# Two-block MetaFormer: each image's halves on the partitions, image by image, and VectorE centring in two norms of image 0

**Profile.** The page is one execution under the profiler, slowest core; times in us unless marked ns, Lnnn a source line. Parts: engine busy times, 40 slices in busy tenths (PEclk is TensorE's granted clock), DMA queues, the critical chain, the costliest instruction groups (busy, mean ns, idle before and its releaser), DMA issues.

```text
span 237.8 us, 3765 instructions; the slowest of 8 cores (233.6 to 237.8 us)
## 1 busy us (share of the span) xinstructions
PE 209.1 (88%) x1239; PEld 100.2 (42%) x1239; DVE 146.0 (61%) x352; ACT 128.3 (54%) x187; POOL 116.9 (49%) x95
## 2 busy tenths in 40 slices
PE   7964888989999797899999999999999599999581
PEld 3943652434423322344343344342456433444270
DVE  1693879894655996246567454547549413757765
ACT  2572278976634971646646535578434355745160
POOL 6550022068677166573957796748626941000042
PEclk9995589999999999999999999999999979999955
DMA  6930000083997000899913620000000000000015
GB/s 145 287 111 4 0 0 1 5 214 100 148 247 157 0 0 19 190 225 255 206 59 77 156 80 0 0 0 4 0 3 3 0 0 0 0 3 0 1 68 204
DMA packets 10547, 17.66 MB, mean 74 GB/s; under 512 B 1200, under 2 KB 10272, under 8 KB 10528
## 3 DMA queue, kind: packets, MB, share of 16 engines
q1 hardware_dynamic: 10384, 17.29, 29.7%
q10 hardware_dynamic: 144, 0.13, 0.2%
HBM read 15.61 MB, written 1.81 MB: 73 GB/s over the span
## 4 chain that ended last, share of the span: by engine, by line
PE 61%; DVE 22%; DMA 5%; POOL 5%; issue 5%; ACT 1%; SPq 0%; DVEq 0%; ACTq 0%; POOLq 0%
PE up L945 19%; PE bank_O L954 15%; PE bank_T L868 6%; PE bank_O L1024 5%; PE bank_N L876 3%; PE bank_O L971 3%; DVE norm_tok L1122 3%; POOL rstd L692 3%; DMA weight_bcast<-cw_scratch 2%; DVE var_sum L1104 2%; DMA const_early<-early 2%; DVE weighted L1226 1%; PE bank_O L868 1%; PE bank_N L999 1%; POOL x L701 1%
## 5 line engine op out<-in xcount | busy, mean ns | idle before, releaser
L701 POOL TENSOR_TENSOR x<-x,weighted 128x448 f32<-128x448 f32 x56 | 63.7, 1139 | 35.0 <-DVE weighted L1226 30.8
L812 ACT ACTIVATE gelu<-up,w_first 128x896 f32<-128x896 f32 x56 | 54.6, 1003 | 39.1 <-PE up L945 24.0
L692 POOL TENSOR_TENSOR rstd<-var_sum,minus_half 112x8 f32<-112x8 f32 x23 | 37.6, 1640 | 40.2 <-DVE var_sum L1104 40.2
L945 PE MATMUL up<-norm,w_first 64*128 64x448 f32 x224 | 52.9, 573 | 2.4 <-ACT gelu L812 1.7
L954 PE MATMUL bank_O<-gelu,w_more 128*64 128x448 f32 x224 | 50.5, 555 | 2.6 <-DVE weighted L1226 1.2
L1226 DVE SCALAR_TENSOR_TENSOR weighted<-bank_O,w_first,weight_bcast 128x448 f32<-128x448 f32 x56 | 37.6, 681 | 21.3 <-PE bank_O L954 17.9
L1104 DVE TENSOR_REDUCE var_sum<-square 112x8 f32<-112x520 f32 x28 | 19.2, 693 | 22.5 <-ACT square L736 22.2
L945 PEld LDWEIGHTS up<-norm,w_first 64*128 64x128 f32 x224 | 18.5, 185 | 26.0 <-issue 23.6
L954 PEld LDWEIGHTS bank_O<-gelu,w_more 128*64 128x64 f32 x224 | 12.8, 135 | 32.9 <-issue 32.4
L712 POOL TENSOR_TENSOR x<-x,x_in 128x448 f32<-128x448 f32 x3 | 4.0, 1338 | 33.1 <-DVE x_in L1312 33.1
L868 PE MATMUL bank_T<-const_early,x 128*112 128x128 f32 x120 | 17.6, 292 | 2.7 <-DVE x L1155 2.6
(11 more groups left out here) (162 smaller groups left out, 227.9 us busy)
## 6 DMA issues: line engine op xcount, KB each, us to landing
weight_bcast<-cw_scratch SPq DMA_DIRECT2D x54, 224.0 KB, 6.5
x_in<-x SPq DMA_DIRECT2D x7, 224.0 KB, 6.0
out<-x SPq DMA_DIRECT2D x7, 224.0 KB, 2.1
w_more<-more SPq DMA_DIRECT2D x1, 626.5 KB, 10.2
w_first<-weights SPq DMA_DIRECT2D x1, 596.0 KB, 9.2
const_late<-late SPq DMA_DIRECT2D x1, 228.5 KB, 7.5
const_early<-early ACTq DMA_DIRECT2D x1, 128.0 KB, 3.9
cw_scratch<-cw_rows SPq DMA_DIRECT2D x1, 112.0 KB, 2.2
```

The lines of the kernel that those rows point to most:

```text
L692: pool.tensor_tensor(RS[:, layer - 1, k, :], VS[:, layer - 1, k, :], HALF_NEG[0:TL, :], ALU.pow).then_inc(s_rs, 1)
L701: pool.tensor_tensor(chunk(X2, k), chunk(X2 if e else X1, k), TMP[:, slot(TMP_RING, "mulw", k, e), :], ALU.add).then_inc(s_acc, 1)
L812: act.activation(G[:, n % G_RING, :, :], Z[BANK[stage]][:, :, 0:T], func, bias=bias[:, e:e + 1]).then_inc(s_free[BANK[stage]], 1)
L945: last = pe.matmul(Z[BANK[stage]][:, i, 0:T], w[h, e, :], src[h, k * T:(k + 1) * T], start=True, stop=True)
```

**Old kernel.**

| | before |
|---|---|
| time, median of 3 runs | 238.49 us (238.2 to 238.72) |
| span of the profiled execution, slowest core | 237.8 us (cores from 233.6 to 237.8) |
| mean granted TensorE clock of that core | 0.938 |
| PE busy | 209.1 us (88%), 1239 matmuls |
| VectorE (DVE) busy | 146.0 us (61%), 352 instructions |
| ScalarE (ACT) busy | 128.3 us (54%), 187 instructions |
| GpSimd (POOL) busy | 116.9 us (49%), 95 instructions |
| chain that ended last | PE 61%, DVE 22%, DMA 5%, POOL 5%, issue 5% |

**Task.**

```python
x = x + _L0_conv_ref(_ln_c(x), L0_conv_W)        # norm 1; one gate per image and channel,
                                                 # from the mean of the normed image
t = _to_tokens(x)
t = t + _L0_ffn_ref(_ln_t(t), ...)               # norm 2; 8 experts, all computed, top 2 weighted
x = _from_tokens(t, x)
x = x + _L1_conv_ref(_ln_c(x), ...)              # norm 3; 1x5 and 5x1 convolutions, dilation 1 and 2
t = _to_tokens(x)
t = t + _L1_ffn_ref(_ln_t(t), ...)               # norm 4; see below
x = _from_tokens(t, x)

def _L1_ffn_ref(x, attention_mask, wr, br, w1, b1, w2, b2):
    weights = (jnp.einsum('bsd,do->bso', x, wr) + br)[..., 0]
    k = max(1, int(CAPACITY * s))
    kk = k - 1 if k > 1 else 1
    _, idx = jax.lax.top_k(weights, k)           # per image: half of its 3136 tokens, less one
    sel_idx = idx[:, :kk]
    sel = jnp.take_along_axis(x, sel_idx[:, :, None], axis=1)
    h = jax.nn.gelu(jnp.einsum('bkd,dh->bkh', sel, w1) + b1)
    y = jnp.einsum('bkh,hd->bkd', h, w2) + b2
    y = y * jnp.take_along_axis(weights, sel_idx, axis=1)[..., None]
    processed = jnp.zeros_like(x).at[batch_idx, sel_idx].set(y)
    return processed + x
```

**Change tried.** The halves of the partitions now hold the top and the bottom half of one image, so each image has four chunks of its own (three of 448 columns and one of 224; the small one is the first of image 0 and the last of image 1), and the chunks of image 0 go ahead of those of image 1. The gate of image 0 needs only its own four chunks. Each image has its own routing selection, eight steps each. The routing weight is spread over the channels by a product (`wspread`) and read by ScalarE (`wread`), GpSimd multiplies and adds (`wmul`, `wadd`), and the mask decides in a predicated copy (`pick`); the mask is spread with float16 products (`mspread`). The first norm has no Newton steps; all square roots are powers on GpSimd. In norms 3 and 4 of image 0, PE transposes only and VectorE takes the mean off (`cen`). The order of all stages and the PSUM bank of each are written out in one list. Cut to its core:

```diff
-ROWS = 8
-T = ROWS * W
-CHUNKS = PIX // T
+HALVES = 2
+SIDE = PIX // HALVES
+QUARTERS = 4
+CHUNKS = IMG * QUARTERS
+ROWS_OF = (4, 8, 8, 8, 8, 8, 8, 4)
+ROW_AT = (0, 4, 12, 20, 0, 8, 16, 24)
+SIDES = [range(0, 1), range(1, 4), range(4, 8)]
...
+STAGES = """
...
+columns 1 @3; wspread 4 @1; columns_read 1; wread 4; ranks 0 @2; count 1 2 @0; decide 1 2; select 1 3; fgelu 6 0; fup 5 1
...
+1; decide 1 7; mspread 3 @5; fgelu 7
+0; hits 1; out 0; wmul 5; wmul 6; fgelu 7 1; ranks 1 @0; out 1; pick 2; wadd 5; out 2; mask 1; fdown 7 @4; mspread 4 @0;
+pick 3; out 3; mspread 5 @5; pick 4; out 4; wspread 7 @1; pick 5; mspread 7 @0; mspread 6 @3; wadd 6; out 5; ffn 7; pick 6;
+out 6; wread 7; wmul 7; wadd 7; pick 7; out 7
...
-                        if (layer, k) in DVE_CENTRED:
+                        if ("cen", layer, k) in STAGED:
                             last = pe.transpose(to, src, ident)
                         else:
                             last = pe.matmul(to, src, col["center"], start=True, stop=True)
...
+                elif name == "cen":
                     layer, k = piece
+                    read = per_token(k, "tc", layer, k)
                     full(dve, "tc", layer, k)
+                    link(dve.tensor_reduce(MEAN[:, 0:groups(k)], read, AX.X, ALU.add))
+                    dve.scalar_tensor_tensor(read, MEAN[:, 0:groups(k)].unsqueeze(2).to_broadcast([TL, groups(k), C]), -1.0 / C, read,
+                                             ALU.mult, ALU.add).then_inc(s_centred, 1)
...
+                elif name == "wspread":
+                    for i, h in enumerate(HALF):
+                        one = col["route"][h, TRIES * i:TRIES * i + 1].to_broadcast([C, C])
+                        last = pe.matmul(wide(k, *stage)[h, :], one, chunk(XH4, k)[h, :], start=True, stop=True)
...
+                elif name == "mspread":
+                    pe.wait_ge(s_mask, place("mask", IMAGE[k]) + 1)
+                    for b in range(TILES[k]):
+                        for i, h in enumerate(HALF):
+                            last = pe.matmul(bank(*stage)[h, b * TL:(b + 1) * TL], own_column(i, k, b), ID16[:, :], start=True, stop=True)
...
+                elif name == "wmul":
+                    pool.tensor_tensor(chunk(FT, k), chunk(FT, k), WB[:, slot(WB_RING, "wread", k), 0:COLS[k]],
+                                       ALU.mult).then_inc(s_wmul, 1)
+                elif name == "wadd":
+                    pool.wait_ge(s_res4, place("resid", k) + 1)
+                    pool.tensor_tensor(chunk(FT, k), chunk(FT, k), chunk(X3, k), ALU.add).then_inc(s_out1, 1)
...
-                elif name == "out_mul":
-                    k, = piece
-                    full(dve, "out_spread", k)
-                    done(dve, "fdown", k)
-                    dve.tensor_tensor(chunk(FT, k), chunk(FT, k), flat("out_spread", k)[:, 0:T],
-                                      ALU.mult).then_inc(s_free[BANK["out_spread", k]], 1)
...
+                elif name == "pick":
+                    dve.wait_ge(s_out1, place("wadd", k) + 1)
+                    frees(dve.copy_predicated(chunk(X3, k), wide(k, "mspread", k).bitcast(I32), chunk(FT, k)), "mspread", k)
```

More of the change, by code:

```diff
@@ L19 @@
 PIX = H * W
-ROWS = 8
-T = ROWS * W
-CHUNKS = PIX // T
+HALVES = 2
+SIDE = PIX // HALVES
 TL = 112
-TILES = T // TL
-NT = PIX // TL
-TOK = TILES * IMG
+QUARTERS = 4
+CHUNKS = IMG * QUARTERS
+ROWS_OF = (4, 8, 8, 8, 8, 8, 8, 4)
+ROW_AT = (0, 4, 12, 20, 0, 8, 16, 24)
+COLS = [r * W for r in ROWS_OF]
+T = max(COLS)
+TILES = [n // TL for n in COLS]
+MAX_TILES = T // TL
+IMAGE = [k // QUARTERS for k in range(CHUNKS)]
+AT_COL = [IMAGE[k] * SIDE + ROW_AT[k] * W for k in range(CHUNKS)]
+FIRST = [a // TL for a in AT_COL]
+NT = IMG * SIDE // TL
+SMALL = [0, 7]
+BIG = [[1, 2, 3], [4, 5, 6]]
+TOK = MAX_TILES * HALVES
 E, HID = 8, 128
@@ L44 @@
 SQ_RING, NT_RING, G_RING, TMP_RING = 2, 3, 4, 3
-BCW_RING, MWB_RING = 2, 4
-POOL_ADDS = (0, 2, 4)
+BCW_RING, WB_RING = 2, 2
 SPREAD = 2
 GATE_ROWS = 32
-GATE_SIDE = P // GATE_ROWS
 IDLE_FIRST = 8
+SIDES = [range(0, 1), range(1, 4), range(4, 8)]
+SIDE_OF = {k: g for g, chunks in enumerate(SIDES) for k in chunks}
+SIDE_COLS = [max(COLS[k] for k in chunks) for chunks in SIDES]
+SHIFT = [SIDE_COLS[SIDE_OF[k]] // TL - TILES[k] for k in range(CHUNKS)]
 EARLY_COLS = dict(center=P, ident=P)
-LATE_COLS = dict(circ=16, norm=16, tri=TL, ones=TL, rank=E, tried=1, pick=IMG * TRIES, other=P, image=IMG * TRIES)
+LATE_COLS = dict(fold=P, circ=QOUT, all=P, tri=TL, ones=TL, rank=E, tried=1, pick=TRIES)
 WEIGHT_COLS = dict(gate=2 * E, gb=E, b1e=E, b2c=E, circ_w=P, up=E * HID)
-MORE_COLS = dict(w2e=E * C, conv=TAPS * 2 * 2 * CO, fup=F_HALVES * HID, fw2=F_HALVES * C, route=IMG * TRIES, fb1=F_HALVES, fb2=1, cb=1, br=1)
+MORE_COLS = dict(w2e=E * C, conv=TAPS * 2 * 2 * CO, fup=F_HALVES * HID, fw2=F_HALVES * C, route=HALVES * TRIES, fb1=F_HALVES, fb2=1, cb=1, br=1)
 def columns(sizes):
@@ L78, in const_tables @@
     p = np.arange(P)
-    img, ch = p // C, p % C
-    same = (img[:, None] == img[None, :]).astype(np.float32)
+    half, ch = p // C, p % C
+    same = (half[:, None] == half[None, :]).astype(np.float32)
     early = {"center": np.eye(P) - same / C, "ident": np.eye(P)}
     late = {
+        "fold": (ch[:, None] == ch[None, :]) * 1.0,
+        "all": np.ones((P, P)),
         "tri": (p[:, None] < np.arange(TL)[None, :]) * 1.0 - 1.0,
@@ L92, in const_tables @@
                 idx = np.where(idx >> (n - 1 - c) & 1 == 1, idx ^ 1 << (n - 1 - t), idx)
[L94 to L103, removed]
+    circ = np.zeros((P, QOUT))
+    for m in range(QOUT):
+        circ[:, m] = 1.0 - 2.0 * (idx[ch] >> (n - 1 - m % n) & 1)
@@ L104, in const_tables @@
+    late["circ"] = circ
+    tried = p % TRIES
     late["tried"] = np.maximum(tried, 1)
-    late["pick"] = (of[:, None] == column // TRIES) * (tried[:, None] == column % TRIES) * (tried[:, None] > 0) * 1.0
-    late["other"] = np.concatenate([(of[None, :] != np.arange(IMG)[:, None]) * -FAR, np.full((1, P), -FAR)])
-    late["image"] = np.concatenate([column[None, :] // TRIES == np.arange(IMG)[:, None], column[None, :] % TRIES == 0]) * 1.0
+    late["pick"] = (tried[:, None] == np.arange(TRIES)[None, :]) * (tried[:, None] > 0) * 1.0
@@ L405, in order @@
-def order():
-    timed = []
-    for name, pieces in TIMETABLE.items():
-        timed += [(at, (name, *piece)) for piece, at in pieces.items()]
-    return [stage for _, stage in sorted(timed, key=lambda m: m[0])]
-ORDER = order()
+STAGES = """
+tc 1 0 @0; sq 1 0; vsum 1 0; tc 1 1 @1; sq 1 1; tc 1 2 @2; tc 1 3 @3; vsum 1 1; sq 1 2; rstd 1 0; vsum 1 2; tc 1 4 @4; tc 1
+5 @5; rstd 1 1; mulT 1 0; sq 1 3; vsum 1 3; sq 1 4; mulT 1 1; vsum 1 4; tc 1 7 @1; rstd 1 2; mulT 1 2; back 1 0 @0; sq 1 5;
+back 1 1 @6; back 1 2 @2; evac 1 0; vsum 1 5; sq 1 7; tc 1 6 @7; rstd 1 3; evac 1 1; mulT 1 3; back 1 3 @3; evac 1 2; evac 1
@@ new lines @@
+0; glog 1 @7; tc 2 2 @5; gsecond 0; back 2 0 @6; evac 1 6; cfold 1 @4; vsum 2 1; glog_rows 1; glog_turn 1 @7; evac 2 0; rstd
+2 1; gboth 0; gsum 0; gate 0; sq 2 2; csq 1; up 0 6 @2; vsum 2 2; cw_rows 0 @4; glog_read 1; cz 1 @6; cw_read 0; mulT 2 3;
+spread 0 @4; store 0; cast 0 2; cmax 1; gelu 0 6; rstd 2 2; spread_read 0; cvec 1 @1; mulT 2 1; up 0 0 @6; gelu 0 0; spread
+1 @0; cneg 1; gscale 3; cpow 1; up 0 4 @1; cast 0 1; up 0 1 @3; gscale 1; mulT 2 2; gelu 0 1; gscale 2; cs 1; gmax 1; up 0 3
@@ new lines @@
+@5; down 0 0 @7; x1 6; down 0 6 @3; mulw 0 0; gelu 0 4; x1 5; gelu 0 3; acc 0 0; down 0 1 @4; x1 7; gelu_table 0; x1 4; up 0
+5 @1; down 0 4 @5; gfirst 1; spread_read 1; back 2 3 @0; gelu 0 5; evac 2 3; mulw 0 1; up 0 2 @1; up 0 7 @6; gelu 0 2; down
+0 3 @0; gsecond 1; down 0 2 @1; mulw 0 2; tc 2 4 @2; gboth 1; mulw 0 3; gexp 1; tc 2 5 @4; acc 0 1; sq 2 4; gelu 0 7; gsum
+1; vsum 2 4; glog 2 @1; glog_rows 2; gate 1; down 0 5 @0; back 2 1 @6; acc 0 2; tc 2 7 @1; sq 2 5; mulw 0 4; cast 0 3; evac
@@ new lines @@
+pick 3; out 3; mspread 5 @5; pick 4; out 4; wspread 7 @1; pick 5; mspread 7 @0; mspread 6 @3; wadd 6; out 5; ffn 7; pick 6;
+out 6; wread 7; wmul 7; wadd 7; pick 7; out 7
+"""
+IDLE_BANK = 7
+def order():
+    stages, bank = [], {}
+    for text in STAGES.split(";"):
+        name, *rest = text.split()
+        piece = tuple(int(n) for n in rest if n[0] != "@")
+        stages.append((name, *piece))
+        for b in rest:
+            if b[0] == "@":
+                bank[stages[-1]] = int(b[1:])
+    return stages, bank
@@ L416, in line @@
+ORDER, BANK = order()
+STAGED = set(ORDER)
+PAIRED = ("up", "fup")
 def line(*names):
@@ L624, in done, with frees, fills, true_row @@
             engine.wait_ge(s_free[BANK[stage]], TURN[stage] + 1)
+        def frees(ins, *stage):
+            return ins.then_inc(s_free[BANK[stage]], 1)
+        def fills(ins, *stage):
+            return ins.then_inc(s_full[BANK[stage]], 1)
         def logits(g):
-            return LG[:, 2 * TILES * GATES[g][0]:2 * TILES * (GATES[g][-1] + 1), :]
```

(204 more changed lines are left out.)

871 lines of the change are left out of this document (309 added, 562 removed), and 74 rows, old and new, of the table TIMETABLE.

**Estimate beforehand.** PE was taken to set the pace, with the two ends open: 238.5 - 5 - 6 - 3.9 + 6.6 + 1.5 + 1 = 232.7 us, and 3 us more from the clock gave 229.5 us, range 220 to 238.

**Outcome.** Change in run time: +18.8%.

| | before | after |
|---|---|---|
| time, median | 238.61 us | 284.29 us |
| ratio, with 95% interval | | 1.188 (1.178 to 1.198) |
| time of the profiled execution | not recorded | 280.75 us |
| span of it, slowest core | 237.8 us | 278.9 us |
| mean granted TensorE clock of that core | 0.938 | 0.895 |

The ratio leaves out the executions in which the cores of a die ran slower, one of four of each kernel (267.11 and 284.24 us), so it is not quite the quotient of the medians.

What follows compares the result with a forecast made beforehand.

Steps and rivals of the forecast that it cites:

- The step that failed: Both ends: image 0's earlier gate gains 5 us; only image 1's half waiting for the last mask gains 6 us.
- The strongest rival: Middle: selections, centring and small steps in VectorE's fixed order hold back expert products; about 244 us, chance of slower 0.13.
- Centring moved to VectorE: Norms 3 and 4 of image 0: PE transposes only, 7 x 0.56 = 3.9 us less PE work.
- PE's added work: PE's full middle: weight spreads add 6.6 us, routing and gate products in more, smaller groups 1.5 us.
- the products that spread the weights: PE's full middle: weight spreads add 7 times the price of an up pair, 0.94 us, so 6.6 us.
- The routing, gate and mask products in more, smaller groups: On PE: routing and gate products in more, smaller groups add 1.5 us.
- the spreading of the mask: Late mask spreads, formerly in the open tail, cost little inside it; no term in the sum.
- The gate of image 0: Head: image 0 passes its gate after half the first norm, image 1's norm as filler; gains 5 us.
- The tail: End: only image 1's pixels await the last mask, image 0's stores run earlier, one predicated copy; gains 6 us.
- New waits: VectorE and GpSimd take on about 10 and 16 us of work in idle time; new waits cost 1 us.
- The clock: Both ends: a clock that stays up instead of falling to 0.54 and 0.61 gives 3 us more.

**Why the prediction was wrong.**

I forecast 229.5 us (220 to 238, faster with a chance of 0.84); the kernel took 284.3, against 238.6 before.

**The main cause** is the access pattern of the loads of x and the stores of the output. Each moves the top and the bottom band of an image in one transfer whose outermost dimension has size 2, and such a transfer keeps 2 of 16 DMA engines busy (share 0.12 to 0.13, 41 to 53 GB/s, two or three packets in flight where the kernel before has 13 to 19). With these transfers issued as two of 64 channels each, and nothing else changed, the kernel took 236.9 us: 47.4 us come back, more than the whole loss of 45.7 us. Splitting the stores alone gave 260.8 us (one execution), so half of the loss lies behind the last result and half at the start. As many transfers split by columns, with the size of 2 kept outermost, took 287.8 us, which excludes the size and the number of the transfers.

**The step that failed** is one that the sum took for granted, that the transfers at both ends stay as they were. It had two gains there: "the change lets image 0 through its gate after half of the first norm", worth 5 us, and "only image 1's half of the pixels waits for the last mask, image 0's selection and stores run under image 1's networks", worth 6 us. Both priced the waits for computation and took the transfers as before, although the rewritten access pattern stood in the diff. No term for the loads and the stores was in the sum. The missing terms were about +24 us in the head and +24 us in the tail.

**The strongest rival** that I named, a middle held back because two routing selections, the centring and many small steps stand in VectorE's fixed order (244 us), is not the cause: from the first expert product to the last mask it took 191.5 us before (34.4 to 225.9) and 189.9 us after (57.2 to 247.1). With the centring taken off VectorE again, 9.3 us of its work, the kernel got slower, not faster. What the second selection costs was not tried by a run; its waits are below.

The other steps can be read from the kernel with the transfers split by halves, which shows what the rest of the change is worth: 2.8 us by the ratio (0.989), not 9. Its 236.9 us lie inside the forecast range, but the terms behind that forecast held only in part. The pieces below do not add up to 2.8 us exactly, since they are read from single cores.

- Centring moved to VectorE, 3.9 us forecast: with PE centring again the kernel was 3.4 us slower (2.6 by the medians), and PE's busy time differed by 3.3 us on the slowest cores. Mechanism right, size nearly.
- PE's added work: the products that spread the weights, 6.6 us forecast, kept PE busy for 8.8 us, some of them at the lower clock. The routing, gate and mask products in more, smaller groups, 1.5 us forecast, went from 20.6 to 24.0 us. Against this stands a saving, which the sum put at nothing: the spreading of the mask went from 6.7 us (28 products in float32) to 3.2 us (56 in float16). In all PE is as busy as before (207.0 us in the mean of eight cores, 207.4 before), where my terms (6.6 + 1.5 - 3.9) gave 4.2 us more.
- The gate of image 0, 5 us forecast: the first expert product came at 32.3 us instead of 34.4, so 2.1 us. Ahead of it PE still runs the gate's chain and the second norm, and now also the small products of image 1's gate and of more groups; which of these holds it was not tried.
- The tail, 6 us forecast: from the end of the last mask to the end it is 9.2 us (226.6 to 235.8), before 11.9 (225.9 to 237.8), so 2.7 us. Four chunks of image 1 still wait for the mask, and the first store of image 0 is issued only at 222.0 us: those stores hardly run under image 1's networks.
- New waits, 1 us forecast: this was mis-sized. Between 160 and 220 us VectorE went from 34.2 to 47.0 us, as two selections run there, and PE was busy 56.6 of 60 us before and 54.7 in the kernel with split transfers, at a granted clock of 0.66 in the last 20 us where it had been 1.00. PE's two largest waits for the selections and the mask in the whole kernel:

```profile
PE bank L844 <- DVE route_tried L1098: 3.2, 3, 1.7
PE bank L851 <- DVE route_equal L1123: 3.0, 2, 2.1
```

  The kernel before has no wait of the first kind. Of the second, 2.1 us come at 225 us, in the open tail, where the kernel before waits 2.0 us for the steps of its own mask (0.9, 0.8 and 0.3); only the other 1.0 us, for image 0's mask, is new. That makes 4.2 us of new waits; against them, PE's wait for the normed tokens behind 160 us fell from 3.0 to 1.3 us.

- The clock, 3 us forecast: it does not stay up at both ends. From 20 to 32 us it is 0.72 instead of 0.54, but from 210 to 222 us it is 0.62 on the slowest core. The cores differ in this: the medians of the dies are 4.4 and 5.7 us shorter than before (234.8 and 235.6 before), the slowest core only 2.0 us (235.8 against 237.8). The fastest core, core 7, in the same stretch:

```profile
210.00:222.00 12.00, 8.17 (x75) 5.05 (x74) 8.72 (x23) 3.27 (x6) 5.32 (x6) 0.86 0.35 84
```

  Its first expert product came 1.2 us earlier than core 0's (31.1 against 32.3), its last mask 9.0 us earlier (217.6 against 226.6).

```profile
core 0: 235.8 us, clock 0.921
...
core 7: 226.7 us, clock 0.963
die 0 (median of its cores): 230.4 us, clock 0.944
die 1 (median of its cores): 229.9 us, clock 0.954
```

  The other executions of this kernel look alike: the fastest core takes 226.0 to 228.7 us, the slowest 233.3 to 236.4, and the longer a core's span, the lower its mean clock (correlation -0.92 over 80 spans). Whether a core falls to the low clock near 210 us was not controlled; that this explains the difference between the cores' spans is argued from these rows, not shown by a run.

**What to carry to other kernels.**

When a layout changes, price the transfers before the arithmetic: write down for every load and store what the outermost dimension now counts, and if it is a small number, issue one transfer per value of it so that the channels stand outermost. The sign in a trace is a DMA share that stays at a few sixteenths while something waits; here 2/16. A slow transfer costs most where nothing else can run, at the start and behind the last result, and a full middle does not pay it back.

**What was not expected of the hardware.**

- A narrow load holds up its queue as well: issues of x took up to 4.55 us each instead of 0.4, so the weights behind them, which are not narrow, left the queue 14 us later than with the split loads (25.27 against 11.45 us).
- In the starved head the first norm's products on x took 421 ns each (median), though the granted clock reads 1.00 there; with the loads split they took 273 ns. Standing alone between waits is not what slows them: on core 0 of the same execution the first four, as much alone, took 272 ns while the clock read 0.92 (6 to 8 us), and the later ones 421 ns while it read 0.50 (12 to 30 us). So 421 ns fits the lower level, 1.2 GHz; why the row of the profiled core reads 1.00 stays open.
- Splitting a store costs hardly any landing time: 112 KB landed 2.3 us (median) after the issue, 224 KB in the kernel before 2.1 us.
